# Storing each 1 MB piece feature by feature, in 4 KB runs in place of 8 KB

**Profiler page.** The page is one execution under the profiler, slowest core; times in us unless marked ns, Lnnn a source line. Parts: engine busy times, 40 slices in busy tenths (PEclk is TensorE's granted clock), DMA queues, the critical chain, the costliest instruction groups (busy, mean ns, idle before and its releaser), DMA issues.

```text
span 57.2 us, 228 instructions; the slowest of 8 cores (56.5 to 57.2 us)
## 1 busy us (share of the span) xinstructions
PE 6.8 (12%) x80; PEld 6.2 (11%) x80; DVE 35.4 (62%) x17; POOL 1.7 (3%) x5
## 2 busy tenths in 40 slices
PE   0030410099960000000000000000000000000000
PEld 0020400099950000000000000000000000000000
DVE  0009679999999999999999999999300000000000
POOL 1000001800000000000000000000000000000000
DMA  0696799999999999999999999999999999999940
GB/s 0 164 291 113 235 312 428 448 402 384 367 355 344 355 367 349 349 355 361 355 332 361 361 361 349 355 338 349 349 344 361 344 361 361 338 344 361 361 155 11
DMA packets 3024, 18.35 MB, mean 321 GB/s; under 512 B 336, under 2 KB 592, under 8 KB 1104
## 3 DMA queue, kind: packets, MB, share of 16 engines
q10 hardware_dynamic: 2448, 16.78, 82.5%
q1 hardware_dynamic: 576, 1.57, 10.5%
HBM read 1.57 MB, written 16.78 MB: 321 GB/s over the span
## 4 chain that ended last, share of the span: by engine, by line
DVE 54%; DMA 8%; DVEq 4%; PE 2%; SPq 1%; issue 0%
DVE products_sb L129 54%; DMA aw_sb<-aw_near 8%; DVEq L43 4%; PE ps_proj L116 2%; SPq L74 1%; SPq L73 1%
## 5 line engine op out<-in xcount | busy, mean ns | idle before, releaser
L129 DVE TENSOR_TENSOR products_sb<-ps_proj,head_sb 128x2048 f32<-128x2048 f32 (+2 forms) x17 | 35.4, 2155 | 5.1 <-PE ps_proj L116 5.1
L112 PE MATMUL ps_proj<-aw_sb,a_twice 64*128 64x64 f32 x48 | 5.4, 420 | 3.9 <-POOL a_twice L90 3.9
L112 PEld LDWEIGHTS ps_proj<-aw_sb,a_twice 64*128 64x128 f32 x48 | 5.2, 328 | 4.1 <-POOL a_twice L90 4.1
L90 POOL COPY a_twice<-aw_sb 128x1536 f32<-128x1536 f32 x1 | 1.5, 1462 | 9.4 <-DMA aw_sb<-aw_far 9.4
L116 PE MATMUL ps_proj<-aw_sb 64*64 64x64 f32 x24 | 0.9, 320 | 2.2 <-DMA aw_sb<-aw_near 2.2
L116 PEld LDWEIGHTS ps_proj<-aw_sb 64*64 64x64 f32 x24 | 0.7, 216 | 2.4 <-DMA aw_sb<-aw_near 2.4
L116 PE MATMUL ps_proj<-head_sb 64*64 64x64 f32 x8 | 0.5, 339 | 3.8 <-DMA head_sb<-head 3.8
L116 PEld LDWEIGHTS ps_proj<-head_sb 64*64 64x64 f32 x8 | 0.3, 203 | 3.8 <-DMA head_sb<-head 3.8
L157 POOL MEMSET const-float32-0.0<- 128x1 f32 x1 | 0.1, 98 | 0.2 <-issue 0.2
L157 POOL MEMSET const-bfloat16-1.0<- 128x1 bf16 x1 | 0.1, 101 | 0.0
L157 POOL MEMSET const-uint8-127<- 128x1 uint8 x1 | 0.1, 101 | 0.0
## 6 DMA issues: line engine op xcount, KB each, us to landing
products<-products_sb ACTq DMA_DIRECT2D x15, 1024.0 KB, 11.2
aw_sb<-aw_far SPq DMA_DIRECT2D x1, 768.0 KB, 7.7
products<-products_sb ACTq DMA_DIRECT2D x1, 768.0 KB, 5.9
head_sb<-b_rest SPq DMA_DIRECT2D x1, 384.0 KB, 3.7
products<-products_sb ACTq DMA_DIRECT2D x1, 256.0 KB, 5.6
head_sb<-head SPq DMA_DIRECT2D x1, 192.0 KB, 3.0
aw_sb<-aw_near SPq DMA_DIRECT2D x1, 192.0 KB, 4.8
```

The costliest lines, as they stand in the source:

```text
L90: nc.gpsimd.tensor_copy(a_twice[:, :, :, :], once.to_broadcast([P, PAIRS - FAR, 2, ROWS])).then_inc(a_doubled, 1)
L112: last = nc.tensor.matmul(ps_proj[:, q, h, k * E:(k + 1) * E], both, w, start=True, stop=True)
L129: nc.vector.tensor_tensor(products[:, a:z].rearrange("p (h g e) -> p h g e", h=2, e=E), proj.to_broadcast(shape), b.to_broadcast(shape), A ...
```

**Old kernel.**

| | before |
|---|---|
| time, median of 3 runs | 59.38 us (59.26 to 59.56) |
| the profiled execution's own time | 59.03 us |
| its span, slowest core | 57.2 us (cores: 56.5 to 57.2) |
| VectorE busy | 35.4 us, in 17 multiplications |
| TensorE matmul busy | 6.8 us |
| DMA | 3024 packets, 18.35 MB (16.78 MB written) |
| a 1 MB store, from issue to landing | 11.2 us, median of 15 |

**Reference program.**

```python
proj = jnp.einsum('bfe,fde->bfd', inputs_A, W)
p = proj[:, :, None, :] * inputs_B[:, None, :, :]
return p.reshape(B_, F_ * F_, E_)          # 512 x 1024 x 64
```

**Change tried.** A piece's region in DRAM was 128 runs, one for each partition, each with both features of the pair (8 KB; 2 KB and 6 KB for the first two pieces). Now the region holds feature 0 of all 128 partitions and then feature 1 of all, so that a partition's row goes to two runs of half the size (4 KB; 1 KB and 3 KB), 512 KB apart in a whole piece. The bytes, the number of stores, their order and the source in SBUF are the same. The host's reordering follows.

```diff
             for n, (a, z) in enumerate(SPANS):
                 act.wait_ge(products_ready, n + 1)
-                place = out[a * P:z * P].rearrange("(p c) -> p c", p=P)
-                act.dma_start(place, products[:, a:z]).then_inc(stored, 16)
+
+                place = out[a * P:z * P].rearrange("(h p c) -> p h c", h=2, p=P)
+                have = products[:, a:z].rearrange("p (h c) -> p h c", h=2)
+                act.dma_start(place, have).then_inc(stored, 16)
...
-            y[c, :, j, :, :, g0:g1] = (flat[a * P:z * P].reshape(2, ROWS, 2, g1 - g0, E)
-                                       .transpose(1, 2, 0, 3, 4))
+            y[c, :, j, :, :, g0:g1] = (flat[a * P:z * P].reshape(2, 2, ROWS, g1 - g0, E)
+                                       .transpose(2, 0, 1, 3, 4))
```

**Predicted.** From about 14 us on the kernel was taken as bound by its stores, at 351 to 352 GB/s. The sum was 59.38 + 0.2 for added packets - 0.1 for a finer last packet = 59.5 us, range 59.1 to 60.7 us.

**After the run.** The edit cost 1.2% of the run time.

The changed kernel is slower: 60.10 us (median of 4 runs, 60.07 to 60.69) against 59.47 us for the kernel before, a ratio of 1.0118 (95% interval 1.0069 to 1.0167). Beside the kernel before on another chip the same pair gave 59.80 against 59.04 us, 1.0128 (1.0073 to 1.0183). So the change costs some 0.7 us.

A forecast was written before the change was run, and what follows sets the result against it.

The forecast's parts named there:

- no change: The whole kernel: its time stays within 0.5% of the kernel before, chance 0.56.
- it is not the engines that set the rate: From about 14 us on: stores bound the kernel at 351 to 352 GB/s, held by memory, not by the engines' own work.
- the 377 ns it takes in the long stretch: Stores in 20 to 50 us: 1289 packets of 8 KB took 16 engines x 30 us x 1.012, 377 ns each.
- the slack: Store packets in the long stretch: some 80 ns of each 377 ns look like waiting for memory, against 293 ns at 448 GB/s.
- the price of an added packet: Stores above 384 GB/s: each added packet's fixed cost shows at some 10 to 20 ns, an estimate; ceiling 70 ns from the loads.
- the cost shows only in 3 to 4 us: The stretch above 384 GB/s: about 14 more packets on each engine, adding 0.1 to 0.3 us.
- the cost vanishes behind the memory: Most of the run: a second packet's fixed cost is hidden as long as it stays below 80 ns.
- the gain of 0.1 us from a finer last packet: End of the kernel: a half-size last packet gives back at most half of 377 ns, entered as 0.1 us.
- The way that was named as the strongest to a slower end: All added packets: 10 ns more on each of 136 is 1.4 us, giving 60.8 us; slower by over 0.5% had 0.30.
- its two reasons: Stores: the 80 ns are the engine's own cost, not slack, or alternating between places 512 KB apart makes memory less efficient.

**Why the prediction was right in part, and where it failed.**

The prediction named 59.5 us, between 59.1 and 60.7, with "no change" the likeliest (0.56) and slower by over 0.5% at 0.30; the kernel took 60.10 us, 1.2% more. The time lies in the range, the likeliest case was not the one that came.

The main cause: the number of store packets. The change adds 136 on each of the 16 engines. A kernel with the same number of packets, but with a partition's two runs side by side (512 B between them) in place of 512 KB apart, lost nearly as much (ratio 1.0093, mean span of the cores +0.54 us against +0.62 for the change), so for the most part it is the packets and not the distance. Packets that wait for nothing start on an engine every 305.9 ns at 8 KB and every 155.3 ns at 4 KB, so an added packet costs 4.7 ns, and 136 of them 0.64 us. That is about the size of the loss, but it is not how the loss is spread: the early packets cost more than their price, the late ones less.

- Right: from about 14 us on it is not the engines that set the rate. Between 20 and 50 us the cores moved 352 GB/s before and after, while engines that wait for nothing could move 428 and 422. That it is the memory which holds them there is the prediction's reading, and no run here tests it by itself. The Trainium skill, in HBM Reference, Specifications (TRN2), gives a core about 358 GB/s when both cores of a pair stream; the trace agrees, at 352.
- Right: an undisturbed 8 KB packet is faster than the 377 ns it takes in the long stretch. It was put at 293 ns from a slice at 448 GB/s, which is more than the engines can move, as a slice counts a packet's bytes where it starts; the packets' own records say 309, so the slack was 68 ns and not 80.
- Too high: the price of an added packet, estimated at 10 to 20 ns. It is 4.7 ns.
- Wrong, the step that failed first: that the cost shows only in 3 to 4 us, on about 14 packets of each engine, 0.1 to 0.3 us. The four early pieces have 32 added packets on each engine, and with only these four stored in two runs the mean span rose by 0.37 us; this is about 60% of the loss. The rate at 10 to 14 us fell from 388 to 363 GB/s in the mean of several traces. At 4.7 ns the 32 packets cost 0.15 us, so the term came near their price by luck: too few packets at too high a price. The other 0.2 us has no term in the prediction. About half of that shows in the traces as engines without work at 10 to 14 us; whether the change brings this about, and where the rest is lost, is open.
- Wrong: that in the long stretch the cost vanishes behind the memory because it is smaller than the slack. With only the other thirteen pieces in two runs the mean span rose by 0.24 us (side by side 0.29), about half of their 104 x 4.7 ns. The slack of 68 ns is a mean: before, 1.6% of the packets there waited for nothing; after, 52% did, and a packet that waits for nothing has no slack to hide in. Yet side by side only 22% waited for nothing, and the loss was no smaller. So how the late part gets through, and where in the 39 us, was not shown.
- Not paid out: the gain of 0.1 us from a finer last packet. The last packet of most cores did take 159 ns in place of 309. But the 16 engines of a core finished their last store 1.58 and 1.79 us apart in two traces (mean of the cores), where it was 0.96 before and 0.97 with the two runs side by side: with the distance the engines end less evenly.
- The way that was named as the strongest to a slower end, 10 ns on each of 136 packets, had the direction right at twice the price: 0.62 to 0.76 us and not 1.4. Neither of its two reasons was the main one: the slack was there, and the distance is a small part of the loss.

**What to carry to other kernels.**

Slack read from a mean rate need not hide a cost: here packets waited 68 ns on average, and still about half of an added 4.7 ns came through. Price a layout for its packets by the time from start to start of packets that wait for nothing, at two sizes. Their recorded durations overlap by 3 to 4 ns, and would have given 9 ns a packet and 1.2 us for this change. Multiplied by the packets on one engine the price gave the size of the loss here (0.64 against 0.62 us), but neither its spread over the stretches nor the loss with four runs of 2 KB in places 256 KB apart (1.9 against 3.45 us), so it is no bound. Add up the stretch before the long steady one separately: it holds 32 of the 136 added packets here, and 0.37 of the 0.62 us.

**What was not expected of the hardware.**

- Two runs 512 KB apart make the rate swing (325 to 384 GB/s from slice to slice, against 333 to 367 side by side) and the packets fall into two groups: in the middle 80% they took 159 to 271 ns, half of them 162 or less, where side by side they took 159 to 228 with a middle of 185. The mean is the same, 190 ns, and so is the rate, 352 GB/s.
- Stores in runs of 2 KB, in four places 256 KB apart, brought the long stretch down to 338 GB/s, below both the 410 of the engines alone and the 352 that longer runs reach. The Trainium skill, in DMA: Bandwidth & Descriptors, Specifications, has transfers of 512 B and more at line rate; with eight cores storing, this case measured 6.2% more time at 2 KB and 1.2% at 4 KB than at 8 KB, and here the measurement decides. Only for 4 KB is it shown that this is mostly the size and not the distance.
